# Half-array transposes, column-half products and a split copy in an xLSTM and expert-attention kernel

**Trace summary.** One profiled execution on the slowest core, in us unless ns is written; L12 is line 12 of the kernel. 1 busy time (PEld: TensorE's weight loads), 2 busy tenths in 40 slices (PEclk: granted clock), 3 DMA queues, 4 the chain that ended last, 5 costly groups with the idle time before them and its releaser, 6 DMA issues.

```text
span 1086.7 us, 25715 instructions
## 1 busy us (share of the span) xinstructions
PE 1056.1 (97%) x8148; PEld 820.1 (75%) x8148; DVE 813.4 (75%) x1956; ACT 859.7 (79%) x2949; POOL 672.6 (62%) x767
## 2 busy tenths in 40 slices
PE   3799999999999999999999999999999999999998
PEld 2577877878777787777878777777777878787786
DVE  6788687777877778687777877778687777867652
ACT  2388788797887878788797887878788797887875
POOL 2176667565756657667565766657667575766655
PEclk8699999999999999999999999999999999999999
DMA  5000000000000000000000000000000000000000
GB/s 192 0 2 2 7 2 0 5 0 5 0 0 5 0 5 0 5 0 0 5 0 5 0 0 5 0 5 0 5 0 0 5 1 6 1 2 6 2 6 6
DMA packets 9493, 7.78 MB, mean 7 GB/s; under 512 B 1896, under 2 KB 8176, under 8 KB 9456
## 3 DMA queue, kind: packets, MB, share of 16 engines
q1 hardware_dynamic: 9024, 7.04, 1.9%
q10 hardware_dynamic: 432, 0.26, 0.1%
HBM read 5.20 MB, written 2.10 MB: 7 GB/s over the span
## 4 chain that ended last, share of the span: by engine, by line
PE 96%; DVE 1%; ACT 1%; issue 1%; DMA 0%; POOL 0%; DVEq 0%; POOLq 0%; ACTq 0%
PE ps_s L878 23%; PE ps_v L902 22%; PE ps_t L890 22%; PE ps_m L861 6%; PE ps_m L919 5%; PE ps_v L867 5%; PE ps_m L862 5%; PE ps_v L808 1%; PE ps_m L808 1%; PE ps_v L837 1%; ACT prob L365 1%; PE ps_m L911 1%; PE ps_m L818 1%; PE ps_m L819 1%; PE ps_m L822 1%
## 5 line engine op out<-in xcount | busy, mean ns | idle before, releaser
L230 POOL TENSOR_TENSOR prob<-prob,fac 128x512 f32<-128x512 f32 x512 | 516.7, 1041 | 301.3 <-DVE fac L660 301.2
L365 ACT ACTIVATE prob<-ps_s,negmax 128x256 f32<-128x256 f32 x1024 | 473.0, 494 | 69.6 <-DVE negmax L648 69.5
L648 DVE TENSOR_REDUCE negmax<-ps_s 128x4 f32<-128x1024 f32 x256 | 304.1, 1218 | 43.4 <-PE ps_s L878 43.4
L371 ACT ACTIVATE probT<-ps_t 128x512 f32<-128x512 f32 x512 | 285.5, 628 | 19.3 <-PE ps_t L890 14.2
L890 PE MATMUL ps_t<-ident,prob 128*128 128x128 f32 x2048 | 275.8, 276 | 0.3 <-ACT probT L371 0.3
L878 PE MATMUL ps_s<-k_m,q_m 64*128 64x256 f32 x2048 | 259.2, 392 | 4.4 <-ACT prob L365 3.3
L890 PEld LDWEIGHTS ps_t<-ident,prob 128*128 128x128 f32 x2048 | 227.0, 141 | 30.5 <-issue 1.6
L902 PE MATMUL ps_v<-probT,v_m 128*64 128x256 f32 x2048 | 249.3, 385 | 0.2 <-DVE o_m L666 0.2
L878 PEld LDWEIGHTS ps_s<-k_m,q_m 64*128 64x128 f32 x2048 | 188.8, 188 | 71.7 <-ACT prob L365 35.1
L365 ACT ACTIVATION_READ_ACCUMULATOR prob<-ps_s,negmax 128x1 f32 x1024 | 231.9, 226 | 0.0
L902 PEld LDWEIGHTS ps_v<-probT,v_m 128*64 128x64 f32 x2048 | 135.6, 136 | 78.6 <-issue 20.4
(11 more groups left out here) (128 smaller groups left out, 854.0 us busy)
## 6 DMA issues: line engine op xcount, KB each, us to landing
out<-xs SPq DMA_DIRECT2D x16, 128.0 KB, 1.8
xs<-in_x SPq DMA_DIRECT2D x1, 640.0 KB, 10.0
q_w<-in_qW SPq DMA_DIRECT2D x1, 512.0 KB, 5.9
k_w<-in_kW SPq DMA_DIRECT2D x1, 512.0 KB, 6.8
v_w<-in_vW SPq DMA_DIRECT2D x1, 512.0 KB, 7.6
v_b<-in_vb SPq DMA_DIRECT2D x1, 512.0 KB, 8.4
o_w<-in_oW SPq DMA_DIRECT2D x1, 512.0 KB, 8.9
w_gates<-in_W ACTq DMA_DIRECT2D x1, 256.0 KB, 2.9
```

What stands on the lines that cost most here:

```text
L230: pool.tensor_tensor(pr, pr, bc(fac[:, u * 4 + 2 * h:u * 4 + 2 * h + 2], T), ALU.mult).then_inc(s["scaled_ready"], 1)
L365: act.activation(prob[u][:, c * T:(c + 1) * T], ps_s[r][:, c * T:(c + 1) * T], ACT.Exp, bias=negmax[:, u * 4 + c:u * 4 + c + 1], accum_out ...
L371: act.activation(probT[2 * (p % 2) + r][:, h * 512:(h + 1) * 512], ps_t[h][:, :], ACT.Copy).then_inc(s["pT_ready"], 1)
L648: dve.tensor_reduce(negmax[:, u * 4:u * 4 + 4], ps_s[r][:, :].rearrange("p (c k) -> p c k", c=4), AX.X, ALU.max, negate=True).then_inc(s[" ...
```

**Old kernel.**

| | before |
|---|---|
| median of three runs | 1088.93 us (1086.73 to 1088.95) |
| the profiled execution's own time | 1088.57 us |
| its span | 1086.7 us |
| granted TensorE clock | 0.987 |
| transposes, matmul records of line 890 | 2048, of 128 columns |
| ScalarE's copies of transposes, line 371 | 512, mean 628 ns, 285.5 us |
| VectorE's row maxima, line 648 | 256, mean 1218 ns, 304.1 us |

**Reference program.**

```python
x = x + xlstm(layernorm(x), W, b, input_bias, scale)          # scans over 256 tokens
h = relu(layernorm(xn @ rW1.T + rb1) * ln_g + ln_b)           # xn = layernorm(x)
gates = top-2 of softmax(h @ rW2.T + rb2), normalised
for each expert e of 8:
    q, k, v = (xn @ W[e].T + bias[e]).reshape(B, S, 16, 8)    # for qW, kW, vW
    p = softmax(q k^T / sqrt(8))                              # per head, 256 x 256
    out += ((p v) @ oW[e].T + ob[e]) * gates[e]
x = x + out
```

**Modification.** A transpose no longer takes 128 rows of probabilities: each is cut into two row halves of 64, which write to the two `ps_t` banks; so one rank fills both banks. VectorE copies the second bank of rank 0, and ScalarE the first bank of rank 0 and, in one instruction, both of rank 1. All other whole-array products are cut into two column halves of 64. In TensorE's cycle the row-half work (transposes of rank 0, scores, transposes of rank 1) comes first, and the column-half work (projections, values) after it. The transposes move from pair `n - 2` to `n - 3`, values from `n - 3` to `n - 4`, the masked sum from `n - 4` to `n - 5`. The small products of router and xLSTM move from `ps_v` to `ps_m`, and some to another place of the cycle. Waits for the transposes are put ahead of the last matmuls of the block before.

```diff
-        ps_t = [ps(f"ps_t{i}", [128, 512]) for i in range(2)]
+        ps_tt = ps("ps_t", [128, 1024])
+        ps_t = [ps_tt[:, i * 512:(i + 1) * 512] for i in range(2)]
...
 # ScalarE
-            def to_sbuf(n, p, r, h):
-                act.wait_ge(s["pT_ps"], 4 * n + 2 * r + h + 1)
-                act.activation(probT[2 * (p % 2) + r][:, h * 512:(h + 1) * 512], ps_t[h][:, :], ACT.Copy).then_inc(s["pT_ready"], 1)
+            def to_sbuf(n, p, r):
+                act.wait_ge(s["pT_ps"], 2 * n + r + 1)
+                dst = probT[2 * (p % 2) + r][:, :].rearrange("p (i o q) -> p o i q", o=2, q=64)
+                if r == 0:
+                    act.activation(dst[:, 0], ps_t[0].rearrange("p (i q) -> p i q", q=64),
+                                   ACT.Copy).then_inc(s["pT_ready"], 1)
+                    return
+                act.activation(dst, ps_tt[:, :].rearrange("p (o i q) -> p o i q", o=2, q=64),
+                               ACT.Copy).then_inc(s["pT_ready"], 1)
...
 # VectorE
+            def to_sbuf(n, p):
+                dve.wait_ge(s["pT_ps"], 2 * n + 1)
+                dst = probT[2 * (p % 2)][:, :].rearrange("p (i o q) -> p o i q", o=2, q=64)
+                dve.tensor_scalar(dst[:, 1], ps_t[1].rearrange("p (i q) -> p i q", q=64), 1.0, None,
+                                  ALU.mult).then_inc(s["pT1_ready"], 1)
...
             def cycle(b, p, q2, q1, q0):
...
+                if exists(n - 3):
+                    to_sbuf(n - 3, (p - 3) % PAIRS)
+                maxes(n, p, 0)
+                maxes(n, p, 1)
...
 # TensorE
+            HALVES = (0, 64)
+            def product(dst, left, right, start=True, stop=True):
+                for o in HALVES:
+                    last = pe.matmul(dst[o:o + 64, :], left[:, o:o + 64], right, start=start, stop=stop,
+                                     skip_group_check=not (start and stop))
+                return last
...
             def v_proj(p, bank=ps_v):
                 for c in range(2):
-                    last = pe.matmul(bank[:, c * 128:(c + 1) * 128], x_cur[:, c * 128:(c + 1) * 128],
-                                     v_w[:, p * 128:(p + 1) * 128], start=True, stop=True)
+                    last = product(bank[:, c * 128:(c + 1) * 128], x_cur[:, c * 128:(c + 1) * 128],
+                                   v_w[:, p * 128:(p + 1) * 128])
...
+            def keys_wait(n, r):
+                pe.wait_ge(s["scaled_ready"], 4 * n + 2 * r + 2)
+                if r == 1 or exists(n - 1):
+                    pe.wait_ge(s["pT_ready"], 2 * n + r)
+                if r == 1:
+                    pe.wait_ge(s["pT1_ready"], n + 1)
             def to_keys(n, p, r):
-                for h in range(2):
-                    pe.wait_ge(s["scaled_ready"], 4 * n + 2 * r + h + 1)
-                    if r == 1 or exists(n - 1):
-                        pe.wait_ge(s["pT_ready"], 4 * n + 2 * r + h - 1)
-                    for j in range(2):
-                        for c in range(2):
-                            last = pe.transpose(ps_t[h][:, c * T + j * 128:c * T + (j + 1) * 128],
-                                                prob[2 * (p % 4) + r][:, h * 512 + j * T + c * 128:h * 512 + j * T + (c + 1) * 128],
-                                                ident[:, :])
-                    last.then_inc(s["pT_ps"], 1)
+                for i in range(8):
+                    h, c, j = i // 4, i // 2 % 2, i % 2
+                    for o in HALVES:
+                        last = pe.transpose(ps_t[o // 64][:, i * 64:(i + 1) * 64],
+                                            prob[2 * (p % 4) + r][o:o + 64, h * 512 + j * T + c * 128:h * 512 + j * T + (c + 1) * 128],
+                                            ident[o:o + 64, o:o + 64])
+                last.then_inc(s["pT_ps"], 1)
...
             def cycle(b, p, q2, q1, q0):
+                if exists(n - 3):
...
+                    to_keys(n - 3, (p - 3) % PAIRS, 0)
                 scores(n, p)
+                if exists(n - 3):
+                    to_keys(n - 3, (p - 3) % PAIRS, 1)
...
+                    ps_v_emptied(n)
+                    v_proj((p + 1) % PAIRS)
+                    small_m_free(p, q2, q1)
+                    qk_proj((p + 1) % PAIRS)
...
+                    values(n - 4, (p - 4) % PAIRS, n + 2 if exists(n + 1) else n + 1)
```

More of the change, by code:

```diff
@@ L385, in cycle @@
                 if q2 is not None and p == 5:
[L386 to L395, removed]
+                    choices_t(q2)
+                for c in range(1, 4):
+                    exp(n, p, 0, c)
+                if exists(n - 3):
+                    to_sbuf(n - 3, (p - 3) % PAIRS, 1)
                 if exists(n + 1):
                     k_evac(n + 1, (p + 1) % PAIRS)
-                exp(n, p, 0, 2)
-                exp(n, p, 0, 3)
                 for c in range(4):
                     exp(n, p, 1, c)
+                if q1 is not None and p == 0:
+                    forget_input(q1)
                 if q1 is not None and p == 1:
-                    forget_input(q1)
-                if q1 is not None and p == 2:
                     output_z(q1)
-                if q2 is not None and p == 6:
-                    choices_t(q2)
+                if q2 is not None and p == 4:
+                    gate_exp(q2)
                 if q1 is not None and p == 7:
                     hidden_tokens(q1)
[L410 to L414, removed]
+            normed_t(0, ps_v)
             forget_input(0)
@@ L449, in _ @@
                 cycle(B - 1, p, None, None, None)
-            for n in (LAST - 1, LAST):
+            for n in (LAST - 2, LAST - 1, LAST):
                 for r in range(2):
-                    for h in range(2):
-                        to_sbuf(n, n % PAIRS, r, h)
+                    to_sbuf(n, n % PAIRS, r)
         @block.vector
@@ L625, in gates, with masks @@
                                   ALU.add).then_inc(s["goh_ready"], 1)
-            def masks(q):
+            def masks(q, bank=ps_m):
                 dve.wait_ge(s["mask_ps"], q + 1)
-                dve.tensor_scalar(seq(mask, q, 2 * T), ps_v[:, :], 1.0, None, ALU.mult).then_inc(s["mask_ready"], 1)
+                dve.tensor_scalar(seq(mask, q, 2 * T), bank[:, :], 1.0, None, ALU.mult).then_inc(s["mask_ready"], 1)
             def q_evac(n, p, b, bank=ps_m):
@@ L673, in cycle @@
                 n = PAIRS * b + p
-                if exists(n - 4):
-                    masked(n - 4, b if p >= 4 else b - 1)
+                if exists(n - 5):
+                    masked(n - 5, b if p >= 5 else b - 1)
+                if q2 is not None and p == 3:
+                    router_hidden(q2)
+                if p == 5 and exists(n - PAIRS):
+                    finished(b - 1)
+                if q2 is not None and p == 6:
+                    masks(q2)
+                if exists(n - 3):
+                    to_sbuf(n - 3, (p - 3) % PAIRS)
+                maxes(n, p, 0)
+                maxes(n, p, 1)
                 if q2 is not None and p == 0:
                     mean_square(q2)
[L678 to L683, removed]
                 if exists(n + 1):
+                    v_evac(n + 1, (p + 1) % PAIRS)
                     q_evac(n + 1, (p + 1) % PAIRS, b if p + 1 < PAIRS else b + 1)
@@ L695, in cycle @@
                     moments_in(q0)
-                if q1 is not None and p == 2:
+                if q1 is not None and p == 1:
                     forget_chunks(q1, 0)
@@ L723, in cycle @@
                     forget_chunks(q1, 2)
-                if p == 3 and exists(n - PAIRS):
-                    finished(b - 1)
+                if q2 is not None and p == 4:
+                    gates(q2)
                 if q1 is not None and p == 5:
                     denominator_chunk(q1, 0)
+                    denominator_chunk(q1, 1)
                 if q1 is not None and p == 6:
-                    denominator_chunk(q1, 1)
                     denominator_chunk(q1, 2)
@@ L793, in _ @@
                 cycle(B - 1, p, None, None, None)
+            masked(LAST - 4, B - 1)
+            to_sbuf(LAST - 2, PAIRS - 3)
+            factors(LAST, PAIRS - 1, B - 1)
+            to_sbuf(LAST - 1, PAIRS - 2)
             masked(LAST - 3, B - 1)
[L795 removed]
             masked(LAST - 2, B - 1)
+            to_sbuf(LAST, PAIRS - 1)
             masked(LAST - 1, B - 1)
@@ L828, in hidden_t, with routed_t, router_hidden @@
                 transpose2(bank, hid, "h_ps")
-            def routed_t(q):
+            def routed_t(q, bank=small_m):
                 pe.wait_ge(s["xn2_ready"], 2 * q + 2)
-                transpose2(ps_v, x_n2, "xn2_ps")
-            def router_hidden(q):
+                transpose2(bank, x_n2, "xn2_ps")
+            def router_hidden(q, bank=small_m):
                 pe.wait_ge(s["xhT_ready"], q + 1)
                 for j in range(2):
```

(113 more changed lines are left out.)

147 lines of the change are left out of this document (62 added, 85 removed).

**Predicted.** The prediction took TensorE, busy 97% of the span, to bound the kernel: 1089 us less 92 for transposes and 13 for the value projection, plus 20 for waits and tail, gave about 1004 us, range 930 to 1080.

**Outcome.** Change in run time: +1.1%.

The kernel after takes 1100.12 us (median of 4 runs, 1098.45 to 1101.79), beside 1088.36 us of the kernel before on the same chip: 1.011 times as long, 95% interval 1.0091 to 1.013. The profiled execution took 1100.47 us, its span is 1098.7 us, the granted TensorE clock 0.988. The change costs about 12 us; 1004 us was forecast.

What follows compares the result with a forecast made beforehand.

Steps and rivals of the forecast that it cites:

- Transposes, a gain of 92 us: TensorE's transposes of probabilities: half transposes run in pairs at 0.09 us, 1.44 instead of 2.16 us a cycle, saving 92 us.
- The case in which the halves take turns, at 1180 us: TensorE's transposes: the two halves' weight loads alternate, 0.7 us more per cycle, about 1180 us; chance of slower 0.17.
- Waits, a charge of 20 us: TensorE's waits, with VectorE's added copies and banks to be freed, and the longer tail: 20 us added.
- a floor of 930 us: VectorE's load over the whole span: 88 us of copies make 901 us busy, forbidding much below 930 us with waits.
- Value projection, a gain of 13 us: TensorE's value projection in column halves with narrower loads: perhaps 0.127 instead of 0.153 us a step, 13 us in all.

**Why the time came out on the other side of the forecast.**

The main cause of the measured outcome: TensorE's saving of 5.6 us a sequence on the transposes is given back, for the greater part, in front of the last scores of a cycle, which now wait until the first rank's banks are copied. VectorE, with router and scan work of other sequences in its queue, comes to its copy late. Scores and that wait take 19.31 us a sequence, where it was 15.43. With VectorE's copy and its waits taken out they took 15.70 us and the kernel 1054.3 us, 46 us less than with the copy.

Counted from start to start over the whole kernel, the transposes take 88 us less; scores with their waits take 57 us more, the small turns 13, values 11, the value projection 7 and all the rest 12. The sum is the 12 us that the change costs. The forecast had 92 and 13 us of gain and 20 us of loss.

**Transposes, a gain of 92 us: the mechanism right, the size by luck.** The forecast was that 32 half transposes, two side by side, cost 0.09 us a pair and 1.44 us a cycle, down from 2.16. Counted from start to start, they fell from 14.92 to 9.30 us a sequence of eight cycles, and by 88 us in all. The pace was 0.54 / 8 = 0.07 us a pair in the undisturbed half of a cycle, and the two halves of a pair start 8 ns apart in the median; so they do run side by side, and the loads, 139 ns each by the records, are not the limit. The size is luck in part, since two errors cancelled: the busy time of 2.16 us a cycle counted the pipeline's tail, since a record lasts 276 ns while the next starts after about 0.12 us (from start to start it was 14.92 / 8 = 1.87), and a pair was cheaper than assumed. The case in which the halves take turns, at 1180 us, did not come.

**Waits, a charge of 20 us: the step that failed.** It was known that VectorE's busy time would come to about 901 us (it came to 924.5) and that both copies must free the banks before the second half of the transposes. But the load was only held against the whole span, as a floor of 930 us. Within a cycle the copy stands in a queue with the masked sum, the maxima and the router's and scan's work, and TensorE asks for it about 1.45 us after the transposes, twelve scores later. In the looped sequences VectorE is busy 57.67 of 65.95 us and late; the scores' group grew by 3.88 us a sequence, 57 us in the whole kernel. In the last sequence, with no such side work (VectorE at 35.86 of 49.54 us), no score waits for the copy: an ordinary cycle fell from 7.20 to 6.52 us, the 0.7 us that the transposes were to give, and without the copy it took 6.51 us. So the forecast fits a cycle without side work, and what it missed is how late VectorE is in the others. Moving the copy to the head of VectorE's cycle took the wait from scores (16.06 us) but gave it to values and to the projections, 65.6 us a sequence instead of 65.95: in the looped sequences VectorE's time is short, wherever the copy stands. Giving the copy to ScalarE, itself busy 52.20 of 64.64 us, left scores at 18.91 us with ScalarE as the releaser, and 64.64 us a sequence.

**The gates, not in the forecast.** The change also put six small gate instructions behind the softmax factors. The factors release GpSimd's scaling, and beside it three groups with two SBUF inputs took 921 ns (g_e), 914 ns (goh) and 591 ns (gate), where they took 175, 176 and 160 ns before; the two with one input kept 169 and 166 ns. With the gates ahead of the factors they took 175, 175 and 161 ns, and the kernel 1084.5 us: 15.6 us less, just under the 1086.8 us of the kernel before beside it. The reorder alone thus turns a small gain into a small loss. With the copy left out, the same reorder moved a sequence by only 0.1 to 0.2 us; the gates cost through the copy that stands behind them and are a part of the wait above. The Trainium skill states the rule (SBUF — State Buffer, Who interferes with whom): a VectorE instruction with two SBUF inputs contends with a GpSimd instruction that reads SBUF, and the later one stands until the other is through; the traces agree, with 921 against 175 ns for the same instruction.

**Value projection, a gain of 13 us: not there.** The forecast took a step from 0.153 to 0.127 us. The 0.153 is busy time with the pipeline's tail; from start to start a step took 0.51 / 4 = 0.127 us before already, and in column halves 0.49 / 4 = 0.122. What grew is a wait that the change brings in: in four cycles of eight a small turn now stands ahead of the projection in the same bank as the next product, which waits for ScalarE to copy it (0.55 to 0.93 us instead of 0.49). So the groups went from 4.07 to 4.73 us a sequence, a loss of 7 us in all. With VectorE's copy taken out they took 5.28 us, so the waits move there too. No run tried another place of the turns.

**Small turns, not in the forecast.** The turns of x_n, x_n2, hid, goh and hr_b became products with the identity, two records of each half: 1.38 to 2.31 us a sequence, 13 us in all. Made whole-array transposes again, in the kernel without the copy, they took 1.74 us instead of 2.30, and the sequence 62.27 instead of 62.67 us. The 11 us of values were not in the forecast either, and no run explains them.

**Head and tail.** Behind the last output projection's start the kernel needs 26.1 us, where it was 21.4: values are one pair later, and the tail's transposes wait for copies (0.62 us twice). The first sequence takes 64.4 us, where it was 61.3: TensorE stands once for 4.92 us until VectorE's copy, and then the granted clock is 0.53 from 79.44 to 86.27 us, the lower of its two levels for nearly all of that stretch. The charge of 20 us was meant for waits and tail together, so the 5 us of the tail cannot be scored apart.

**What to carry to other kernels.**

When work moves to an engine that has slack on average, ask per cycle: when does the waiting engine need the result, and what stands ahead of it in the receiver's queue at that moment? A share of the span is no answer where the load differs from cycle to cycle: here the same copy cost 46 us in the kernel as a whole and nothing in the cycles in which VectorE had little else to do. A price for a queue that is never idle is better taken from start to start than from busy time, which counts the pipeline's tail. And when an order is changed, look at which instructions come to run beside GpSimd's: a handful of tiny ones cost 15.6 us of 1100 here.

**What the runs showed of the hardware that was not expected.**

The same loop's code is sometimes loaded again. On the queue q8 the kernels before and after loaded 21 and 31 instruction blocks; the kernel without VectorE's copy 67, and the one that also had the gates ahead of the factors 130. These are 4 and 11 times nine more than 31, and 4 and 11 looped rounds of these executions were long. In such a round TensorE stands at the loop's top; its timeline in the kernel with both edits:

```profile
504.20 0.64 PE L817 MATMUL ps_m<-ident,hid 128*64 128x128 f32 x8
509.08 0.71 PE L909 MATMUL ps_t<-ident,prob 64*128 64x64 f32 x16 [4.25 <-issue]
509.60 3.36 PE L893 MATMUL ps_s<-k_m,q_m 64*128 64x256 f32 x16
```

The idle time is 4.25 us, and two blocks start to load as it begins, at 504.8 and 505.2 us; the kernel after loads none on this queue between 158 and 894 us. The 16 scores behind it take 3.36 us, where they take about 2.0 elsewhere: after that idle time the granted clock was 0.63 from 509.08 to 512.70 us, at the lower of its two levels for most of the stretch, against 1.00 in an undisturbed sequence. With the same TensorE program it happened in one round when only VectorE's copy stood at the head of its cycle, and in none in the kernel after, so the program's size alone does not decide. The Trainium skill (Runtime: NRT & Kernel Launch, Instruction fetch mechanics) says that code comes in blocks of 16 KiB and that a taken branch to a block that is not held waits for its load; the 2.13 MB in 130 loads agree with the block's size. What decides whether a round loads again was not tried and stays open.
